# Four buffers instead of three for the slot rows and gathered weights of a sorted expert loop

## The edit

The slot rows and the gathered weights get a fourth buffer each, laid on columns of att that the norm of this stage has used before; so the first loads into the fourth buffers also wait for h_sum0, the last read of those columns. The load of the rows of tile j+4 waits for the turning of tile j, and stands in the queue's program ahead of the store of tile j, that is, right behind the store of tile j-1. Before, the load of tile j+3 stood behind the store of tile j. The gather of weights for tile j waits for the down matmuls of tile j-4 instead of j-3.

```diff
--- before.py
+++ after.py
@@ -322,8 +322,8 @@
         c_loaded, w_loaded, rest_loaded = sem("constants_loaded"), sem("first_weights_loaded"), sem("other_weights_loaded")
         scattered, slots_zeroed = sem("rows_scattered"), sem("slots_zeroed")
         rows_stored = [sem(f"expert_rows_stored{n}") for n in range(2)]
-        slots_loaded = [sem(f"slots_loaded{n}") for n in range(3)]
-        table_loaded = [sem(f"expert_loaded{n}") for n in range(3)]
+        slots_loaded = [sem(f"slots_loaded{n}") for n in range(4)]
+        table_loaded = [sem(f"expert_loaded{n}") for n in range(4)]
         combined = [sem(f"rows_combined{n}") for n in range(3)]
         slots_in = nc.dram_tensor("slots_in", (MAXT * SLOTS, D), F32, kind="Internal").ap()
         slots_out = nc.dram_tensor("slots_out", (MAXT * SLOTS, D), F32, kind="Internal").ap()
@@ -1494,8 +1494,8 @@
         t_cmp, t_expert, t_rows = ar.take(MAXT * E1), ar.take(MAXT), ar.take(MAXT).bitcast(U32)
         pos_f, pos = ar.take(2 * DT), ar.take(2 * DT).bitcast(U32)
         en_rows = ar.take(3 * CH)
-        wide_e = [ar.take(ROW) for _ in range(3)]
-        slot_rows, slot_x = [ar.take(SLOTS) for _ in range(3)], [ar.take(SLOTS) for _ in range(2)]
+        wide_e = [ar.take(ROW) for _ in range(3)] + [att[:, 0:ROW]]
+        slot_rows, slot_x = [ar.take(SLOTS) for _ in range(3)] + [att[:, ROW:ROW + SLOTS]], [ar.take(SLOTS) for _ in range(2)]
         slot_h, slot_y = [ar.take(4 * SLOTS) for _ in range(2)], [ar.take(SLOTS) for _ in range(2)]
         back = [ar.take(2 * CH) for _ in range(2)]
         zeros = back[0][:, 0:D]
@@ -1560,9 +1560,9 @@
 
             def slots_turned(j):
                 ps = fill(pe, f"x{j}", f"x{j}_read")
-                pe.wait_ge(slots_loaded[j % 3], 16 * (j // 3 + 1))
+                pe.wait_ge(slots_loaded[j % 4], 16 * (j // 4 + 1))
                 for k in range(2):
-                    ins = pe.transpose(ps[:, k * P:(k + 1) * P], slot_rows[j % 3][:, k * P:(k + 1) * P], C("ident"))
+                    ins = pe.transpose(ps[:, k * P:(k + 1) * P], slot_rows[j % 4][:, k * P:(k + 1) * P], C("ident"))
                 ins.then_inc(*did(f"x{j}"))
 
             def slots_up(j):
@@ -1570,9 +1570,9 @@
                     ps = fill(pe, f"su{j}.{half}", f"sg{j}.{2 * half + 1}")
                     if half == 0:
                         pe.wait_ge(*after(f"x{j}_read"))
-                        pe.wait_ge(table_loaded[j % 3], 16 * (j // 3 + 1))
+                        pe.wait_ge(table_loaded[j % 4], 16 * (j // 4 + 1))
                     for f in (2 * half, 2 * half + 1):
-                        ins = pe.matmul(ps[:, f % 2 * SLOTS:(f % 2 + 1) * SLOTS], wide_e[j % 3][:, f * P:(f + 1) * P], slot_x[j % 2],
+                        ins = pe.matmul(ps[:, f % 2 * SLOTS:(f % 2 + 1) * SLOTS], wide_e[j % 4][:, f * P:(f + 1) * P], slot_x[j % 2],
                                         start=True, stop=True)
                     ins.then_inc(*did(f"su{j}.{half}"))
 
@@ -1582,7 +1582,7 @@
                     for f in range(4):
                         pe.wait_ge(*after(f"sg{j}.{f}"))
                         ins = pe.matmul(ps[:, k * P:(k + 1) * P], slot_h[j % 2][:, f * SLOTS + k * P:f * SLOTS + (k + 1) * P],
-                                        wide_e[j % 3][:, 4 * P + f * D:4 * P + (f + 1) * D], start=f == 0, stop=f == 3)
+                                        wide_e[j % 4][:, 4 * P + f * D:4 * P + (f + 1) * D], start=f == 0, stop=f == 3)
                 ins.then_inc(*did(f"sy{j}"))
 
             def mixed(c):
@@ -1850,7 +1850,7 @@
                         a.wait_ge(*after(f"sy{j - 2}"))
                     a.wait_ge(*last())
                     a.activation(slot_h[j % 2][:, f * SLOTS:(f + 1) * SLOTS], bank("scalar", f"su{j}.{f // 2}")[:, f % 2 * SLOTS:(f % 2 + 1) * SLOTS],
-                                 ACT.Gelu, bias=wide_e[j % 3][:, 8 * P + f:8 * P + f + 1]).then_inc(*did(f"sg{j}.{f}"))
+                                 ACT.Gelu, bias=wide_e[j % 4][:, 8 * P + f:8 * P + f + 1]).then_inc(*did(f"sg{j}.{f}"))
             a.preload_act_table_set("natural_log_exp_and_others")
             for c in ORDER:
                 square(c)
@@ -1873,10 +1873,12 @@
 
         def experts_gpsimd(g):
             def weights_in(j):
-                if j >= 3:
-                    g.wait_ge(*after(f"sy{j - 3}"))
-                g.indirect_dma_start(out=wide_e[j % 3], out_offset=None, in_=table,
-                                     in_offset=bass.IndirectOffsetOnAxis(ap=t_rows[:, j:j + 1], axis=0)).then_inc(table_loaded[j % 3], 16)
+                if j >= 4:
+                    g.wait_ge(*after(f"sy{j - 4}"))
+                if j == 3:
+                    g.wait_ge(*after("h_sum0"))
+                g.indirect_dma_start(out=wide_e[j % 4], out_offset=None, in_=table,
+                                     in_offset=bass.IndirectOffsetOnAxis(ap=t_rows[:, j:j + 1], axis=0)).then_inc(table_loaded[j % 4], 16)
             g.wait_ge(*after("t_rows"))
             weights_in(0)
             weights_in(1)
@@ -1911,17 +1913,19 @@
             sp.dma_start(wt[:, 0:third_at - second_at], weights[:, second_at:third_at]).then_inc(second_loaded, 16)
 
             def slots_read(j):
-                if j >= 3:
-                    sp.wait_ge(*after(f"x{j - 3}"))
-                sp.dma_start(rows_of(slot_rows[j % 3]), tiles_of(slots_in, j)).then_inc(slots_loaded[j % 3], 16)
+                if j >= 4:
+                    sp.wait_ge(*after(f"x{j - 4}"))
+                if j == 3:
+                    sp.wait_ge(*after("h_sum0"))
+                sp.dma_start(rows_of(slot_rows[j % 4]), tiles_of(slots_in, j)).then_inc(slots_loaded[j % 4], 16)
             sp.wait_ge(scattered, 16 * 2 * DT)
-            for j in range(3):
+            for j in range(4):
                 slots_read(j)
             for j in range(MAXT):
+                if j + 4 < MAXT:
+                    slots_read(j + 4)
                 sp.wait_ge(*after(f"sy{j}_read"))
                 sp.dma_start(tiles_of(slots_out, j), rows_of(slot_y[j % 2])).then_inc(rows_stored[j % 2], 16)
-                if j + 3 < MAXT:
-                    slots_read(j + 3)
 
 
         ar = new_arena()
```

## What the kernel has to compute

```python
h = (x - mu) * jax.lax.rsqrt(var + LN_EPS) * ln_g + ln_b
logits = jnp.einsum('btd,ed->bte', h, w_r) + b_r          # 8 experts
topk_vals, topk_idx = jax.lax.top_k(logits, K)            # K = 2
gates = jax.nn.softmax(topk_vals, axis=-1)
hf = h.reshape(B * T, d)
hid = jax.nn.gelu(jnp.einsum('nd,edf->nef', hf, W1) + b1, approximate=False)   # 128 -> 512
expert_stack = jnp.einsum('nef,efd->ned', hid, W2) + b2                        # 512 -> 128
gathered = jnp.take_along_axis(expert_stack, idx_flat[:, :, None], axis=1)
mixed = jnp.sum(gathered * gates_flat[:, :, None], axis=1).reshape(B, T, d)
return x + mixed
```

## The kernel as it stood

| what | value |
|---|---|
| time, median of 3 runs | 1354.01 us (1352.89 to 1355.71) |
| the profiled execution's own time | 1349.67 us |
| its span | 1347.8 us |
| TensorE busy | 1001.5 us (74%) |
| VectorE busy | 669.8 us (50%) |
| ScalarE busy | 497.8 us (37%) |
| GpSimd busy | 164.3 us (12%) |
| granted TensorE clock, mean | 0.899 |
| share of "DMA arena<-slots_in" in the chain that ended last | 5% |

### One profiled run, no edit

One profiled execution on the slowest core, in us unless ns is written; L12 is line 12 of the kernel. 1 busy time (PEld: TensorE's weight loads), 2 busy tenths in 40 slices (PEclk: granted clock), 3 DMA queues, 4 the chain that ended last, 5 costly groups with the idle time before them and its releaser, 6 DMA issues.

```text
span 1347.8 us, 34959 instructions
## 1 busy us (share of the span) xinstructions
PE 1001.5 (74%) x15196; PEld 590.6 (44%) x15196; DVE 669.8 (50%) x1156; ACT 497.8 (37%) x758; POOL 164.3 (12%) x125
## 2 busy tenths in 40 slices
PE   0298899667868678877966668655689799678878
PEld 0144444433656335545755556322344344343344
DVE  7134454444545358857410111456457567474674
ACT  0164353124222367846322222133322022355644
POOL 6400000000000002212501113300001010110110
PEclk9999998968989789987987889777799889789899
DMA  8230000000000000005223332100000000000001
GB/s 331 89 139 3 3 3 3 3 1 0 5 4 4 1 1 3 4 24 204 66 70 93 92 88 63 30 29 0 1 1 2 1 2 2 1 3 1 1 3 32
DMA packets 24710, 47.37 MB, mean 35 GB/s; under 512 B 2288, under 2 KB 19056, under 8 KB 22896
## 3 DMA queue, kind: packets, MB, share of 16 engines
q1 hardware_dynamic: 19776, 30.94, 6.4%
q0 software_dynamic: 4784, 14.20, 3.3%
HBM read 37.53 MB, written 7.60 MB: 33 GB/s over the span
## 4 chain that ended last, share of the span: by engine, by line
PE 51%; DVE 19%; ACT 12%; DMA 6%; issue 6%; POOL 3%; SPq 1%; DVEq 0%; ACTq 0%; POOLq 0%
PE psum L580 11%; PE psum L898 6%; DMA arena<-slots_in 5%; PE psum L2124 4%; PE psum L1584 4%; PE psum L1262 3%; PE psum L790 2%; PE psum L2131 2%; PE psum L832 2%; PE psum L422 2%; PE psum L987 2%; PE psum L1548 2%; POOL arena L1902 2%; PE psum L2151 2%; PE psum L1575 1%
## 5 line engine op out<-in xcount | busy, mean ns | idle before, releaser
L774 POOL TENSOR_TENSOR att<-att,cs 128x1024 f32<-128x1024 f32 x14 | 26.5, 1892 | 773.7 <-DVE att L767 766.6
L580 PE MATMUL psum<-xa,wt 128*128 128x512 f32 (+1 forms) x208 | 105.5, 643 | 9.7 <-SPq L377 4.2
L898 PE MATMUL psum<-xa,wt 128*128 128x512 f32 x192 | 98.5, 628 | 8.2 <-DVE arena L1043 7.0
L1852 ACT ACTIVATE arena<-psum,arena 128x256 f32<-128x256 f32 x76 | 36.1, 474 | 123.5 <-PE psum L1575 117.2
L1262 PE MATMUL psum<-att,wt 128*32 128x64 f32 x3072 | 57.0, 223 | 18.0 <-DVE att L1290 9.9
L2124 PE MATMUL psum<-arena,wt 128*128 128x512 f32 x128 | 60.0, 613 | 4.9 <-DVE arena L2167 4.9
L580 PEld LDWEIGHTS psum<-xa,wt 128*128 128x128 f32 x208 | 39.3, 203 | 52.2 <-issue 38.2
L1262 PEld LDWEIGHTS psum<-att,wt 128*32 128x32 f32 x3072 | 46.8, 111 | 29.2 <-DVE att L1290 14.9
L1283 ACT ACTIVATE att<-psum 128x128 f32<-128x128 f32 x96 | 26.6, 277 | 78.3 <-PE psum L1262 74.9
L1139 ACT ACTIVATE arena<-psum,cs 128x512 f32<-128x512 f32 x64 | 44.0, 687 | 30.2 <-PE psum L898 25.7
L1794 DVE COPY arena<-psum 128x256 f32<-128x256 f32 x19 | 8.1, 425 | 93.8 <-PE psum L1565 93.6
(11 more groups left out here) (363 smaller groups left out, 2104.2 us busy)
## 6 DMA issues: line engine op xcount, KB each, us to landing
arena<-in_x SPq DMA_DIRECT2D x8, 1024.0 KB, 7.4
wt<-in_w SPq DMA_DIRECT2D x3, 2048.0 KB, 11.7
wt<-in_w SPq DMA_DIRECT2D x1, 3592.0 KB, 19.3
slots_in<-arena SPq DMA_DIRECT2D x1, 2432.0 KB, 10.5
arena<-slots_in SPq DMA_DIRECT2D x19, 128.0 KB, 4.3
slots_out<-arena SPq DMA_DIRECT2D x19, 128.0 KB, 1.9
wt<-in_w SPq DMA_DIRECT2D x1, 1792.0 KB, 9.6
out<-arena SPq DMA_DIRECT2D x4, 256.0 KB, 2.3
```

The costliest lines, as they stand in the source:

```text
L580: ins = pe.matmul(ps[0:m, 0:rhs.shape[-1]] if len(rhs.shape) == 2 else ps[0:m, :].rearrange("p (a b) -> p a b", b=rhs.shape[-1]), lhs, rhs ...
L774: g.tensor_tensor(at.vz.rearrange("p (n x d) -> p n x d", x=2, d=16), at.vt.rearrange("p (n d) -> p n d", d=16).unsqueeze(2).to_broadcast( ...
L898: pe.matmul(ps, W(name, f * P, (f + 1) * P), part(xa, c), start=True, stop=True).then_inc(*did(f"{name}{c}.{f}"))
L1852: a.activation(slot_h[j % 2][:, f * SLOTS:(f + 1) * SLOTS], bank("scalar", f"su{j}.{f // 2}")[:, f % 2 * SLOTS:(f % 2 + 1) * SLOTS], ACT.G ...
```

## Expected

The prediction took the sorted experts' tile loop to be bound by the round trip of the slot rows. From 1354 us it took 55 us of idle time and 10 us for the clock, giving 1289 us, range 1276 to 1306.

## On the chip

The kernel now needs 5.8% less time.

The changed kernel takes 1277.89 us (median of 4 runs, 1274.11 to 1282.83) against 1354.86 us for the kernel before (4 runs). The ratio is 0.9416, with a 95% interval of 0.9373 to 0.9458. On the 1354.01 us measured before that is 1274.9 us, 79 us less. The profiled execution took 1280.18 us, its span is 1278.4 us.

A forecast was written before the change was run, and what follows sets the result against it.

The forecast's parts named there:

- the loop was bound by the round trip of the row loads: Sorted experts' tile loop: TensorE idles 54.9 us before the transposes, all ending on slot-row loads; one load takes 4.22 us.
- the idle time goes nearly whole: Tile loop: loads issued two iterations earlier are covered twice over, so the 54.9 us of TensorE idle time nearly vanish.
- a clock term comes on top: Tile loop: without idle time the granted clock rises from 0.81, shrinking 103 us of matmuls by about 20 us; 10 counted.
- factor of 0.19: Tile loop: share by which 103 us of matmuls would shrink at full clock instead of 0.81, about 20 us.
- the gather of weights could hold the loop back: Tile loop: gathers alone might set a 6 us iteration, leaving about 40 us of gain, 1314 us; no separate chance given.
- The fear that doubled traffic would stretch the transfers past 10 us: Tile loop: gathers and loads slow, 19 x 1.5 us more, about 1380 us; slower by over 0.2% given 0.02.
- nothing moves behind the last store: Outside the tile loop: nothing in front of the first tile or behind the last store changes.

## Looking back

### Why the direction was right and the size too small

**The main cause.** In an iteration TensorE does an up step for one tile (8 matmuls in the trace, with the expert's first matrix), turns the rows of the next (2 transposes), and does a down step for an earlier one (16 matmuls, with the second matrix). Each tile's load of slot rows was issued behind the store of a tile whose last matmul came too late: one up step later TensorE already needed the rows, and the load takes 4.3 us. TensorE idled 54.9 us in 16 iterations. Issued earlier, the load is wholly covered, and the turning matmuls no longer wait. The loop, from its first down step to the landing of its last store, took 147.3 us before. With TensorE's idle time filled by spare matmuls, and nothing else changed, it took 132.6 us at the full clock; the changed kernel takes 69.1 us at the same clock. So 63.5 us is what the round trip of the loads cost at full speed, and 14.7 us is what the lower clock added to it. Together they are 78.2 us, and the kernels' medians are 77 us apart.

**That the loop was bound by the round trip of the row loads: right.** Four buffers for the weights alone changed nothing (ratio 0.9981, 0.9949 to 1.0013). One iteration more of lead for the row loads, either by issuing them ahead of a store with three buffers or by a fourth buffer behind the store, gave 1276.7 and 1278.3 us (one run each), close to the full change at 1277.9; their loops took 71.7 and 71.8 us against 69.1. The Trainium skill, "DMA: Bandwidth & Descriptors", section "Rules for kernel authors", says to issue a transfer early, compute, and wait on its semaphore late, so that its fixed cost overlaps. The trace agrees: the load still takes 4.3 us, and none of it is left in the chain.

**That the idle time goes nearly whole: right.** The prediction took 55 us for it, and the matmuls of the loop now run without idle time.

**That a clock term comes on top, counted at 10 us: right in kind, mis-sized.** This is the step that failed. The prediction allowed 20 us if the loop held the full clock and took half of it, since the clock might fall in part. It did not fall at all: the granted clock was 1.00 throughout. In the 16 iterations that took 136.26 us before, TensorE was busy for 81.31 us and idle for 54.95 us at a granted clock of 0.85; the same 419 matmuls now take 59.75 us, without idle time, at 1.00. That is 81.31 - 59.75 = 21.6 us of busy time where 10 were counted. The last two tiles and the last store, 11.05 us before at 0.85 and 9.38 us now, give 1.7 us more. So 55 + 10 should have been 55 + 23 = 78. The predicted 1289 us lies 14 us above the 1274.9 us of the ratio, which is 1.1 us under the low end of the range of 1276 to 1306; the interval of the ratio, 1269 to 1281 us, reaches into it.

Not all of the 23 us is the clock. Where an iteration of the kernel before ran at 1.00, it still had more busy time than the 3.73 us of an iteration now (its length, the busy time of TensorE, its weight loads, VectorE, ScalarE and GpSimd, the granted clock, DMA share and GB/s):

```profile
742.25:749.93 7.68, 3.93 (x27) 3.40 (x27) 0.85 (x2) 1.90 (x4) 0.94 (x1) 1.00 0.32 103
```

After a wait the turning has no up step right ahead of it to overlap with: it adds 0.41 us here (0.44 us in the run with spare matmuls) and 0.22 us in the changed kernel. By this iteration that is about 0.2 us each time, some 3 us in 16, for which the prediction had no term. The clock's own part is then about 20 us, which is the figure that the prediction halved. That its factor of 0.19 came out so near is in part luck. It is the loss of a mean clock of a stretch that holds idle time too, from 713 to 753 us, and applied to all matmuls alike, while the down steps went from 44.88 to 31.20 us (30% less) and the up steps from 34.57 to 30.28 us (12% less).

The 23 us do not contradict the 14.7 us of the run with spare matmuls. There the round trip of the load still stands, and the up step runs beside it, so the 4.3 us that the up steps got shorter only lengthen the wait; the turning still follows a wait. Most of the other 8 us are these two, and they come back only when the wait is gone.

The Trainium skill, "TensorE: Matmul & The Clock Gate", section "Loop structure matters more than you think", sets a loop that waits for a DMA in each iteration, whose matmuls run cold, against one whose matmuls follow back to back and stay warm. The trace agrees with both: 0.85 with a gap of some 3.4 us in each iteration (down steps of 1.79 to 3.43 us), 1.00 without gaps, and 1.00 in the old loop once its gaps were filled.

**That the gather of weights could hold the loop back: not with four buffers, but with three it would have.** With the weights back on three buffers the kernel took 1293.9 us, 16 us more than the change. The gather lands some 5 us after the down step that frees its buffer, more than an iteration of 3.74 us and less than two. The prediction gave the gather 8 to 11 us in two iterations; two iterations take 7.5 us, which was still enough. The fear that doubled traffic would stretch the transfers past 10 us did not come true. At 199 GB/s instead of 93 the medians stayed at 4.3 us for loads and 4.8 us for gathers, and inside the loop no load took more than 4.5 us (4.6 before) and no gather more than 4.9 us (5.0 before). The longest gather of the changed kernel, 6.7 us, was issued ahead of the loop.

**That nothing moves behind the last store: right as far as the spread lets one see.** That part took 518 us in the profile before, 527 us in the profile of the changed kernel, and 521 to 530 us in the profiles of five variants.

### What to carry to other kernels

Compare the time from the event that lets a load be issued to its landing with the work that lies between that event and its use, at the speed the loop will have once the wait is gone; a feed that has no wait in today's profile (here the weights, worth nothing alone and 16 us with the rest) may be the next one. Lead can come from one more buffer or from an earlier place in the queue; either brought nearly all of the gain. A single late load can still cost time then: with the early place and three buffers one load took 5.8 us and held TensorE up for 1.4 us. That both together leave room for such a load follows from their longer lead, but no load was late in the loop of the changed kernel, so this was not tested. When a wait in every iteration lowers TensorE's clock and the change leaves no gap, count the wait and the matmul time at the full clock, as an iteration that ran at the full clock shows it. As long as the wait stands, a part of what the clock costs is hidden behind it (here the 4.3 us of the up steps).

### What was not expected

Spare matmuls made a kernel faster: 448 more of them on constants, about 53 us of TensorE work, took 14.6 us (9 to 20) off: they lay in idle time, and the granted clock in the loop was 1.00 with them instead of 0.85. Gaps of up to 1.5 us in every second iteration, left by the gathers with three buffers, did not lower it. And the time behind the loop, in which the kernels do the same work, differed between profiles by up to 12 us (518 to 530), so a comparison of two profiles' spans may mislead by as much. The loop's own length is sharper: with four buffers for the weights alone, which changed nothing, it was 147.2 us against 147.3.
